# Two expert stages on one core: first tiles inside the rotation's last rounds, and the closing additions split over three engines

### What does this kernel compute?

```python
x = x + L0_attn(x)          # a fast-weight scan, one training step per position
x = x + L0_xattn(x, ctx)    # cross attention, 16 heads, 77 keys
x = x + L0_ffn(norm(x))     # mixture of experts, below
x = x + L1_attn(norm(x))    # self attention with ALiBi
x = x + L1_xattn(x, ctx)
x = x + L1_ffn(norm(x))     # mixture of experts, below

def ffn(x):                 # 8 experts, the best 2 for each token
    logits = x @ W_router + b_router
    top_vals, top_idx = top_k(logits, 2)
    w = softmax(top_vals)
    return sum(w[:, j] * (relu(x @ W1[e] + b1[e]) @ W2[e] + b2[e]) for j, e in enumerate(top_idx))
```

### What was edited?

Routing groups go from five (5, 5, 2, 2, 2) to four (5, 5, 2, 4). From the sixth batch on, two batches are scattered in a round where it was one, and in GpSimd's order the scatter stands behind the routing statistics. The first two transposes, the copies of their results and the `up` products of the first tile move from the head of each expert stage into rounds 21 and 22 of the first rotation, and into rounds 19 and 20 (of `x1`) of the second. The last four batches are scattered one behind each of the first four tile stores. At the end of `f1` the rows of the first expert are loaded on the SyncE queue and those of the second on the ScalarE queue; nine batches are added by VectorE, and seven are scaled by ScalarE and added by GpSimd.

```diff
-GROUPS = (5, 5, 2, 2, 2)
+GROUPS = (5, 5, 2, 4)
...
+        per = 1 if b < GROUPS[0] else 2
-        rounds.append(max(known, rounds[-1] + 1) if rounds else known)
+        rounds.append(max(known, rounds[-per] + 1) if len(rounds) >= per else known)
...
-FIRST_POOL = ((2, "rstd"), (2, "norm"), (0, "slope0"), (7, "rnorm"), (0, "slope1"), (9, "scat"), (2, "kT"), (6, "rrstd"))
+FIRST_POOL = ((2, "rstd"), (2, "norm"), (0, "slope0"), (7, "rnorm"), (0, "slope1"), (6, "rrstd"), (9, "scat"), (2, "kT"))
...
-    rounds = dict(scat=[r if r is None else r + FIRST_SCATTER for r in SCATTER_ROUND], weights=[20, 21, 22] + (NB - 3) * [None])
+    rounds = dict(scat=[r if r is None else r + FIRST_SCATTER for r in SCATTER_ROUND], weights=once(20, 21, 22), first_turns=once(21), first_x=once(21), first_up=once(22))
...
-                staggered(rotation(FIRST_PE, {**ts["tensor"](pe), **x0["tensor"](pe)}))
-                f0["tensor"](pe)
-                staggered(s1["tensor"](pe) + later(x1["tensor"](pe)))
-                f1["tensor"](pe)
+                first_turns, first_up, run_0 = f0["tensor"](pe)
+                staggered(rotation(FIRST_PE, {**ts["tensor"](pe), **x0["tensor"](pe), "first_turns": first_turns, "first_up": first_up}))
+                run_0()
+                first_turns, first_up, run_1 = f1["tensor"](pe)
+                of_x1 = x1["tensor"](pe)
+                staggered(s1["tensor"](pe) + later(of_x1[0:3] + [(once(19), first_turns), (once(20), first_up)] + of_x1[3:]))
+                run_1()
 
...
-        return [(SCATTER_ROUND, scatter), (-1, rstd_of), (LAG - 1, route_rstd), (0, masked_k), (2, add_bias)]
+        return [(-1, rstd_of), (LAG - 1, route_rstd), (SCATTER_ROUND, scatter), (0, masked_k), (2, add_bias)]
...
+POOL_ADDS = [b for b in range(NB - 1) if b % 2]
...
+    def from_rows(g, j):
+        return back[:, GT * g:GT * (g + 1), j, :], yo[NB * P * j + GT * P * g:NB * P * j + GT * P * (g + 1), :].rearrange("(b p) d -> p b d", p=P)
...
-        last["scatter"](NB - 4)
         place(FIRST)
-        last["scatter"](NB - 3)
         for n in numbers:
             if n + 1 < LAST:
                 place(n + 1)
             store(n)
-            if n == FIRST + 1:
-                last["scatter"](NB - 2)
-            if n == FIRST + 2:
-                last["scatter"](NB - 1)
+            if n - FIRST < LATE:
+                last["scatter"](NB - LATE + n - FIRST)
+        if out is not None:
+            for n, b in enumerate(POOL_ADDS):
+                for j in range(2):
+                    pool.wait_ge(weighted, 2 * n + j + 1)
+                    wait(pool, added, 2 * n + j)
+                    nc.gpsimd.tensor_tensor(x[:, b, :], back[:, b, j, :], x[:, b, :], ALU.add).then_inc(added, 1)
...
+        def first_x(b, p):
+            copy_x(FIRST)
+            copy_x(FIRST + 1)
...
+        def finish():
+            copy_y(LAST - 1)
+            if out is not None:
+                for n, b in enumerate(b for b in range(NB) if b not in POOL_ADDS):
+                    dve.wait_ge(y_loaded[b // GT], 16 * 4)
+                    for j in range(2):
+                        wait(dve, combined, 2 * n + j)
+                        nc.vector.scalar_tensor_tensor(x[:, b, :], back[:, b, j, :], wts[:, j, b:b + 1], x[:, b, :],
+                                                       ALU.mult, ALU.add).then_inc(combined, 1)
+
...
+            if out is not None:
+                for u in range(NY):
+                    act.wait_ge(y_stored[u], stored(u))
+                for g in groups:
+                    nc.scalar.dma_start(*from_rows(g, 1)).then_inc(y_loaded[g], 16)
+                for b in POOL_ADDS:
+                    act.wait_ge(y_loaded[b // GT], 16 * 4)
+                    act.wait_ge(wts_ready, 3 * (q + 1))
+                    for j in range(2):
+                        nc.scalar.activation(back[:, b, j, :], back[:, b, j, :], ACT.Copy, scale=wts[:, j, b:b + 1]).then_inc(weighted, 1)
...
-        last["banks"]()
-        turn_x(FIRST)
-        turn_x(FIRST + 1)
-        for n in numbers:
-            up(n)
-            if n + 2 < LAST:
-                turn_x(n + 2)
-            if n == FIRST:
-                last["rank"]()
-            if n == FIRST + 2:
-                last["last_row"]()
-            if n > FIRST:
-                down(n - 1)
-        down(LAST - 1)
+        def first_turns(b, p):
+            last["banks"]()
+            turn_x(FIRST)
+            turn_x(FIRST + 1)
+
+        def first_up(b, p):
+            up(FIRST)
+
+        def run():
+            for n in numbers:
+                if n > FIRST:
+                    up(n)
+                if n + 2 < LAST:
+                    turn_x(n + 2)
+                if n == FIRST:
+                    last["rank"]()
+                if n == FIRST + 2:
+                    last["last_row"]()
+                if n > FIRST:
+                    down(n - 1)
+            down(LAST - 1)
+
+        return first_turns, first_up, run
...
-            of = slice(GT * g, GT * (g + 1))
-            for j in range(2):
-                sp.dma_start(back[:, of, j, :], yo[NB * P * j + GT * P * g:NB * P * j + GT * P * (g + 1), :].rearrange("(b p) d -> p b d", p=P)).then_inc(y_loaded[g], 16)
+            for j in range(2 if out is None else 1):
+                sp.dma_start(*from_rows(g, j)).then_inc(y_loaded[g], 16)
         if out is not None:
             for g in groups:
-                sp.wait_ge(combined, 2 * GT * (g + 1))
+                up_to = range(GT * (g + 1))
+                sp.wait_ge(combined, 2 * sum(b not in POOL_ADDS for b in up_to))
+                sp.wait_ge(added, 2 * sum(b in POOL_ADDS for b in up_to))
```

More of the change, by code:

```diff
@@ L124 @@
 FIRST_PE = ((3, "score"), (0, "aT"), (1, "aq"), (0, "a"), (4, "tp0"), (5, "po"), (0, "eT"), (2, "turn_in"), (1, "gw2"), (4, "tp1"), (1,
-    "out"), (0, "e_"), (7, "rturn"), (0, "dh"), (4, "tp2"), (8, "rank"), (2, "project"), (0, "g2"), (0, "g1"), (4, "mix"), (0, "g1b"), (7,
+    "out"), (0, "e_"), (7, "rturn"), (21, "first_turns"), (22, "first_up"), (0, "dh"), (4, "tp2"), (8, "rank"), (2, "project"), (0, "g2"), (0, "g1"), (4, "mix"), (0, "g1b"), (7,
     "rlogit"))
-FIRST_DVE = ((5, "scale"), (8, "choose"), (3, "max"), (0, "eTa"), (5, "res"), (1, "w2n"), (0, "slope2"), (0, "slope3"), (1, "comb"), (0,
+FIRST_DVE = ((5, "scale"), (8, "choose"), (21, "first_x"), (3, "max"), (0, "eTa"), (5, "res"), (1, "w2n"), (0, "slope2"), (0, "slope3"), (1, "comb"), (0,
     "da"), (8, "address"), (8, "plan"), (3, "shift"), (1, "count"), (0, "w1n"), (5, "rcount"), (0, "b1n"), (0, "w2Tn"))
@@ L130, with once @@
     "c_q"), (3, "exp"), (7, "c_rlg"), (20, "weights"))
-FIRST_POOL = ((2, "rstd"), (2, "norm"), (0, "slope0"), (7, "rnorm"), (0, "slope1"), (9, "scat"), (2, "kT"), (6, "rrstd"))
+FIRST_POOL = ((2, "rstd"), (2, "norm"), (0, "slope0"), (7, "rnorm"), (0, "slope1"), (6, "rrstd"), (9, "scat"), (2, "kT"))
+def once(*rounds):
+    return list(rounds) + (NB - len(rounds)) * [None]
 def rotation(table, stages):
     assert len(table) == len(stages), (sorted(stages), table)
-    rounds = dict(scat=[r if r is None else r + FIRST_SCATTER for r in SCATTER_ROUND], weights=[20, 21, 22] + (NB - 3) * [None])
+    rounds = dict(scat=[r if r is None else r + FIRST_SCATTER for r in SCATTER_ROUND], weights=once(20, 21, 22), first_turns=once(21), first_x=once(21), first_up=once(22))
     return [(rounds.get(name, lag), stages[name]) for lag, name in table]
@@ L308, in _ @@
             def _(dve):
[L309 to L312, removed]
+                first_x, run_0 = f0["vector"](dve)
+                staggered(rotation(FIRST_DVE, {**ts["vector"](dve), **x0["vector"](dve), "first_x": first_x}))
+                run_0()
+                first_x, run_1 = f1["vector"](dve)
+                of_x1 = x1["vector"](dve)
+                staggered(s1["vector"](dve) + later(of_x1[0:1] + [(once(19), first_x)] + of_x1[1:]))
+                run_1()
             @block.scalar
             def _(act):
-                weights, tiles = f0["scalar"](act)
+                weights, run_0 = f0["scalar"](act)
                 staggered(rotation(FIRST_ACT, {**ts["scalar"](act), **x0["scalar"](act), "weights": weights}))
[L318 to L321, removed]
+                run_0()
+                weights, run_1 = f1["scalar"](act)
+                staggered(s1["scalar"](act) + later(x1["scalar"](act) + [(once(18, 19, 20), weights)]))
+                run_1()
             @block.tensor
             def _(pe):
-                staggered(rotation(FIRST_PE, {**ts["tensor"](pe), **x0["tensor"](pe)}))
-                f0["tensor"](pe)
-                staggered(s1["tensor"](pe) + later(x1["tensor"](pe)))
-                f1["tensor"](pe)
+                first_turns, first_up, run_0 = f0["tensor"](pe)
+                staggered(rotation(FIRST_PE, {**ts["tensor"](pe), **x0["tensor"](pe), "first_turns": first_turns, "first_up": first_up}))
+                run_0()
```

(40 more changed lines are left out.)

### What did one profiled run look like?

How to read it: one execution, slowest core, us unless ns; L and a number is a source line. 1 busy time by engine, 2 the same in 40 slices (tenths; PEclk the granted TensorE clock), 3 DMA queues, 4 the chain that set the end, 5 groups by cost and what they waited for, 6 DMA issues and landing times.

```text
span 746.7 us, 18707 instructions
## 1 busy us (share of the span) xinstructions
PE 610.8 (82%) x6219; PEld 489.2 (66%) x6234; DVE 499.1 (67%) x1443; ACT 432.9 (58%) x897; POOL 367.4 (49%) x666
## 2 busy tenths in 40 slices
PE   2897999999998748799648999986997864889970
PEld 1485677777776537799625667665665653779970
DVE  7553557767758637465347999885998883745536
ACT  1452368866765324688415767665785643368840
POOL 5711434545568465566542434323556846456650
PEclk9997569978878567999958999999999986799995
DMA  7239993000000012222190000000000001222215
GB/s 191 41 109 326 327 327 129 1 2 2 9 12 20 22 37 68 58 72 73 45 351 5 2 2 3 2 3 1 2 4 15 23 19 43 65 59 72 70 36 169
DMA packets 41823, 52.62 MB, mean 70 GB/s; under 512 B 11023, under 2 KB 36865, under 8 KB 41441
## 3 DMA queue, kind: packets, MB, share of 16 engines
q1 hardware_dynamic: 37185, 42.07, 18.7%
q0 software_dynamic: 4544, 9.35, 3.8%
HBM read 40.97 MB, written 28.22 MB: 93 GB/s over the span
## 4 chain that ended last, share of the span: by engine, by line
PE 52%; DVE 14%; issue 9%; POOL 7%; DMA 2%; ACT 1%; another core or an unknown queue 1%; SPq 1%; POOLq 0%; ACTq 0%; DVEq 0%
PE p_pT L1450 9%; PE p_s L1436 6%; PE p_o L1476 5%; PE p_s L1730 5%; PE p_o L1481 4%; POOL yo L1616 4%; PE p_in L1740 3%; PE p_o L1740 2%; DVE x_prob L1132 2%; PE p_s L1427 2%; DVE x L1678 2%; PE p_in L1407 1%; DVE x_inv L1139 1%; DVE x_top L1122 1%; PE p_in L1401 1%
## 5 line engine op out<-in xcount | busy, mean ns | idle before, releaser
L1685 ACT ACTIVATE own_scores<-pack 128x1156 f32 x59 | 68.9, 1167 | 23.4 <-issue 12.3
L1085 POOL DMA_INDIRECT xs<-send,x_index x64 | 64.3, 1004 | 21.6 <-issue 16.4
L1730 PE MATMUL p_s<-back,own_scores 128*128 128x128 f32 x472 | 67.0, 288 | 0.1
L1347 ACT ACTIVATE x_pT<-p_pT 128x512 f32<-128x512 f32 (+1 forms) x96 | 49.0, 526 | 29.8 <-PE p_pT L1450 27.9
L1730 PEld LDWEIGHTS p_s<-back,own_scores 128*128 128x128 f32 x472 | 61.9, 205 | 0.4 <-issue 0.3
L1450 PE MATMUL p_pT<-sq,x_prob 128*128 128x128 f32 x320 | 58.7, 314 | 2.3 <-ACT x_pT L1347 1.6
L1616 POOL DMA_INDIRECT yo<-own_scores,to_row x39 | 38.1, 978 | 40.3 <-DVE own_scores L1656 23.0
L1122 DVE TENSOR_REDUCE x_top<-p_s 128x12 f32<-128x924 f32 (+2 forms) x48 | 47.0, 1006 | 12.1 <-PE p_s L1436 11.9
L1649 DVE TENSOR_SCALAR back<-p_s,own_scores 128x128 f32<-128x128 f32 x118 | 35.9, 346 | 28.1 <-PE p_s L1730 17.4
L1616 POOL DMA_INDIRECT yo<-back,to_row x39 | 38.1, 978 | 31.3 <-issue 16.8
L1339 ACT ACTIVATE x_prob<-x_prob 128x1024 f32<-128x1024 f32 x64 | 42.8, 716 | 15.4 <-DVE x_prob L1132 15.2
(11 more groups left out here) (281 smaller groups left out, 1709.1 us busy)
## 6 DMA issues: line engine op xcount, KB each, us to landing
xs<-in_blank SPq DMA_DIRECT2D x2, 8707.5 KB, 43.7
pack<-in_pack SPq DMA_DIRECT2D x16, 578.0 KB, 29.3
back<-xs SPq DMA_DIRECT2D x78, 64.5 KB
back<-yo SPq DMA_DIRECT2D x16, 256.0 KB, 4.6
x<-in_x SPq DMA_DIRECT2D x4, 256.0 KB, 4.5
xs<-send,x_index POOLq DMA_INDIRECT x64
out<-x SPq DMA_DIRECT2D x4, 256.0 KB, 2.3
yo<-back,to_row POOLq DMA_INDIRECT x39
```

The costliest lines, as they stand in the source:

```text
L1085: nc.gpsimd.indirect_dma_start(m["xs"][q][:, :], bass.IndirectOffsetOnAxis(index[:, j, b:b + 1], 0), send[:, b, j, :], None).then_inc(scat ...
L1347: nc.scalar.activation(pT[:, of, :].rearrange("k c q -> k (c q)"), p_pT[:, 0 if beside else g % 2, 0:P * len(sets[g])], ACT.Copy).then_inc ...
L1685: nc.scalar.activation(ws[n % NW], pack[:, bass.ds(e, 1), :].rearrange("p a w -> p (a w)"), ACT.Copy).then_inc(ws_ready, 1)
L1730: ins = mm(p_h[n % 2][k // 2][:, P * (k % 2):P * (k % 2 + 1)], ws[n % NW][:, P * k:P * (k + 1)], xT[:, n % 2, :], start=True, stop=True)
```

### How fast was the old version?

| what | us |
|---|---|
| median of 3 runs | 767.2 (751.72 to 770.34) |
| the profiled execution's own time | 748.63 |
| its span | 746.7 |
| TensorE busy | 610.8 (82%) |
| VectorE busy | 499.1 (67%) |
| ScalarE busy | 432.9 (58%) |
| GpSimd busy | 367.4 (49%) |

### What happened to the run time?

Run time went up by 2.1%.

| | before | after |
|---|---|---|
| median of 10 runs each, us | 754.03 (747.61 to 770.34) | 769.48 (762.28 to 783.0) |
| the profiled execution's own time, us | 748.63 | 774.16 |
| its span, us | 746.7 | 772.4 |

The changed kernel takes 1.0211 times as long (95% interval 1.0163 to 1.026): slower, by 15 us; whether by more than 2% the interval leaves open. The profiled execution of after (774.16) is longer than the runs that are compared, so beside its rotation stand the same stretches of the kernel of the third experiment (span 768.6).

The account below looks back on a forecast made before the run. Expert tiles were taken to be held until the last batch is routed. A firm 4.8 us at the end plus the joints' likeliest 1 gave about 6 us (0.8%) saved: median 757 us, range 741 to 766.

Parts of the forecast that it names:

- the rotations as unchanged: Rotation rounds: the prediction has the change act only at the two joints and the end, with no cost for the rounds.
- the joints 0 to 3 us, likeliest 1: Both joints into the expert stages: together they save 0 to 3 us, likeliest 1.
- the tenth batch's scatter come 4 us sooner: Second joint: doubled scatters per round bring this scatter from 624.89 to about 621, so rows come some 4 us sooner.
- the last choice of experts begin as before: Second joint: TensorE waits on drawn-in transposes with both last logits still to do, so the choice begins near 636, as before.
- a saving of 4.8 us at the end firm: End: VectorE and GpSimd both finish near 739 where VectorE ended at 743.97, 4.8 us less.
- VectorE's eighteen additions: End: 32 additions take 13.37 us, 0.418 each; eighteen take 7.5.
- GpSimd's own additions: End: fourteen at 0.457 us plus an estimated 0.1 wait each take 7.8, behind a first ScalarE scaling of about 0.31.
- Its rival: Expert stages: scatters between tile stores and blocked transposes cost 10 us each, 783 us; slower by over 2% given 0.06.

Follow-up runs that it names:

- the third experiment: The kernel before with only the new routing groups, two batches scattered a round, GpSimd's new order and late scatters; first tiles and end as before: 766.59 us, ratio 1.0261.

### Why the change made it slower, where a small saving was forecast

Forecast was 757 us, 741 to 766, a saving of about 6 us (0.8%), most likely within 2% of before; measured 769.48 against 754.03 on the same chip, ratio 1.0211 (1.0163 to 1.026). The 757 hid a part of the miss: by the prediction's own sums it stands for some 763 less 6 (20 us on top of no saving were put at 783), while the kernel before measured 754.03.

**The main cause is the new order of GpSimd's stages in a rotation, with the routing statistics ahead of the scatter.** With only the old order put back, the changed kernel measured 1.0006 (0.9973 to 1.0038): some 2.05 points, or 15 us, come from that edit. It was put back in both rotations at once; no run tried one alone. Two ways are seen in the traces. Of the 25.5 us between the profiled executions of the changed kernel with the new and with the old order, the first rotation up to its round 11 makes 4.8, its rounds 11 to 20 make 13.2, the joints 7.2, and all else 0.4. (A round is the time from one batch's scaling on VectorE to the next's; a joint runs from a rotation's last scaling to the first expert tile's bias.)

- *The clock of the first rotation.* In rounds 11 to 16 the kernel before alternates between rounds at 2.4 GHz throughout (10.0 to 10.3 us) and rounds with a mean granted clock of 0.62 (13.4 to 13.9 us). With the new order four of six are slow and a fifth in part, and the next four rounds fall from 0.70 to 0.64: 7.7 and 6.6 us, behind 4.6 us in the rounds ahead of them. The kernel with the new order but without the drawn-in tiles and with the old end (766.59 us) has the same lengths, 78.95 and 47.00. Not every kernel with the old order alternates strictly, but rounds 11 to 20 take 104.9 to 113.0 us in the six of them that were traced and 122.3 or more in all five with the new order. TensorE is busy for all but 0.1 us of each slow round by the records, and the one round at 2.4 GHz throughout is about as long with the new order (10.5) as before (10.0 to 10.3). So, as far as the records go, the time goes with the level and not with a wait within the round.
- *The joints.* GpSimd's ready scatters of rows stand behind statistics that VectorE has not delivered; one such wait is 6.18 us. With the old order the two joints measured 16.6 and 15.8 us, with the new one 19.8 and 19.8; before the change, 22.6 and 22.8.

Why the clock stays low more often with this order is open. The first scatter of after starts at 206.35 us, so in rounds 11 to 13 (up to 199.16), where the clock is already lower, the edit does no more than swap the statistics of 0.8 us with the key masking of 0.7 us. No run made that swap by itself. The sequence of levels also varies from execution to execution: with the old groups put back, one execution of the new order alternated as before and lost its time in the next four rounds.

Now the steps of the prediction.

**It took the rotations as unchanged, and this is the step that failed.** It named the drawn-in transposes, the scatters and the closing part, and gave GpSimd's new order no price. Rounds 11 to 20 of the first rotation alone cost 14.3 us in the profiled execution (125.97 against 111.68), more than twice what the rest was to save.

**It gave the joints 0 to 3 us, likeliest 1; they gained 5.8.** It had the tenth batch's scatter come 4 us sooner by two batches a round, and the last choice of experts begin as before, behind the drawn-in transposes. The scatter does come 3.9 us sooner against the last scaling (0.4 us behind it, before 4.3), but that this is the 4 of the forecast is luck: with the old order it comes 6.3 us ahead of the scaling, 10.6 sooner, and the new order takes 6.7 of that back. The last logits do wait behind the drawn-in transposes. Wrong was that the last choice would begin as before: the rank product that follows it comes 15.1 us behind the last scaling, where it was 18.0. With the old order it is 11.1, and the joints gain 13.0. The gain goes with the doubled scatters: two batches a round, alone, measured 0.985 (0.9755 to 0.9945) and made the joints 3.3 and 5.1 us shorter. The drawn-in tiles alone measured 1.0124 (1.0048 to 1.02) and made the first joint 3.4 us longer.

**It called a saving of 4.8 us at the end firm; the end became 2.1 us longer.** Its own terms, 7.8 us behind 730.60 and a scaling of 0.31, give an end at 738.7 and 5.3 us rather than 4.8. Two terms failed. VectorE's eighteen additions were put at 7.5 us by the 0.418 from start to start of before; from the first to the last they took 9.69 (754.22 to 763.91), the last ten 0.54 from start to start, while GpSimd was adding beside it; 0.41 us of it was a wait for rows. From the first load to the last store's landing 3.6 us were won. And the drain that ends GpSimd's program, 10.32 us long and hidden under the additions before, was left out; it now starts with GpSimd's last addition and runs 5.9 us past the last store's landing (772.1 against 766.24). GpSimd's own additions were sized rightly: 466 ns against 457, and with the estimated wait of 0.1 us between them 588 ns from start to start against 557. The closing part alone measured 1.0101 (1.0003 to 1.0198), its end 2.2 us longer.

The Trainium skill, "GPSIMD Engine Reference", section "Specifications", says that GpSimd shares its SBUF interfaces with VectorE, with contention from VectorE instructions that have two SBUF inputs. The trace agrees: the same addition, with two inputs in SBUF, took 0.35 us by its record before and up to 0.57 while GpSimd added too.

**Its rival, both expert stages held up by 10 us each by the scatters behind the tile stores and the drawn-in transposes, came true by half and is not the main cause.** The expert stages grew by 5.9 and 4.0 us, and the prediction's sum had no term for that. The last group of four with its late scatters, alone, measured 1.0069 (1.0031 to 1.0107) with 5.8 and 4.7; but with the old groups and places put back into the changed kernel it stayed slow, 1.0342 (1.0277 to 1.0406; five runs from 763.68 to 779.14).

So the changed kernel with the old order ends level because its joints gain 13.0 us and pay 5.7 and 4.0 in the expert stages and 2.4 at the end.

### What carries over to other kernels?

An edit to the order of an engine that is half idle has a price too: look for ready work that the new order puts behind a wait, and read the granted clock round by round, since here, where TensorE alternated between its two levels, a swap of short instructions on another engine cost more than the change was to bring. Before moving work onto another engine at the end of a kernel, read what that engine still has to do after its last instruction, and price the old engine's work as it runs beside the new one. When several edits come as one, try each inside the whole as well as alone: here three parts multiplied to roughly 1.005 and together gave 1.026.

### What did the runs show of the hardware that was not expected?

- GpSimd's closing drain takes 9.2 to 10.3 us in all eleven traces and ends 8.8 us after GpSimd's last instruction before and 8.7 after, where it began 14.8 us behind its last indirect transfer (748.14 to 762.9). Before, it cost nothing, since GpSimd finished 20.7 us ahead of the last store's landing.
- VectorE's additions of 128x128 floats came 0.418 us apart alone and 0.54 while GpSimd added tiles of its own (records of 0.35 and up to 0.57 us).
- With near equal work by the records, a round of the rotation takes about 10 us or about 14, by the granted clock, and the two can alternate round by round.
- In every kernel TensorE's records leave a gap of 3.5 to 7.2 us early in the first expert stage. Before and after, from the timelines:

```profile
302.86 0.61 DVE L1649 TENSOR_SCALAR back<-p_s,own_scores 128x128 f32<-128x128 f32 x2 [4.89 <-remote]
...
303.61 2.05 PE L1740 MATMUL p_o<-own_scores,back 128*128 128x128 f32 x8 [3.77 <-DVE back L1649]
```

```profile
318.75 0.61 DVE L1669 TENSOR_SCALAR back<-p_s,own_scores 128x128 f32<-128x128 f32 x2 [4.82 <-remote]
...
319.50 2.04 PE L1780 MATMUL p_in<-own_scores,back 128*128 128x128 f32 x8 [6.92 <-DVE back L1669]
```

The relu on VectorE that ends the gap had itself waited for TensorE's `up` products (`p_s`), whose last record ahead of it ends 3.1 us earlier before and 6.3 us earlier after. So VectorE is not what holds TensorE there; what does is not shown. The gap is 3.2 us longer after, where the stage grew by 5.9; but the late scatters alone made the stage 5.8 us longer with a gap of 3.5, so the gap is not shown to be the reason.
